# Two graph layers on one core: shorter column sums for places 4 to 6, statistics moved, one more split unit

**Profiler page.** The page is one execution under the profiler, slowest core; times in us unless marked ns, Lnnn a source line. Parts: engine busy times, 40 slices in busy tenths (PEclk is TensorE's granted clock), DMA queues, the critical chain, the costliest instruction groups (busy, mean ns, idle before and its releaser), DMA issues.

```text
span 578.0 us, 6582 instructions
## 1 busy us (share of the span) xinstructions
PE 527.9 (91%) x1992; PEld 355.2 (61%) x1992; DVE 448.4 (78%) x827; ACT 311.4 (54%) x522; POOL 100.6 (17%) x116
## 2 busy tenths in 40 slices
PE   0855998999959999999999999898999999999997
PEld 0322443444434666767777778675788788887785
DVE  2567787888879567957678989887888888888885
ACT  3355223230004429455577768785666767677673
POOL 0000000000000000015466666888000000000000
PEclk9976999999989999999999999999999999999999
DMA  8999999999967976500000000008899999999931
GB/s 337 430 414 428 422 415 418 391 402 391 423 258 255 358 296 255 219 2 2 0 2 1 2 0 2 0 23 303 322 372 376 359 366 392 384 359 399 381 149 30
DMA packets 27533, 149.36 MB, mean 258 GB/s; under 512 B 2880, under 2 KB 7152, under 8 KB 14448
## 3 DMA queue, kind: packets, MB, share of 16 engines
q1 hardware_dynamic: 22752, 145.76, 63.8%
q10 hardware_dynamic: 4752, 3.24, 1.8%
HBM read 146.90 MB, written 2.10 MB: 258 GB/s over the span
## 4 chain that ended last, share of the span: by engine, by line
PE 61%; DMA 11%; DVE 11%; POOL 7%; issue 4%; ACT 3%; SPq 1%; POOLq 0%; DVEq 0%; ACTq 0%
PE ps L1353 18%; PE ps L1258 14%; PE ps L1359 10%; DMA slots<-adj 5%; DMA strips<-adj_t 5%; PE ps L1336 4%; PE ps L1238 4%; POOL accs L597 4%; PE ps L1240 4%; PE ps L1239 3%; POOL accs L599 2%; DVE slot_r L1043 2%; DVE accs L1137 1%; DMA slots<-adj_h 1%; POOL mixed_lo L608 1%
## 5 line engine op out<-in xcount | busy, mean ns | idle before, releaser
L1147 DVE TENSOR_TENSOR adj_lo<-units,adj_hi 128x2048 fp32r<-128x2048 f32 x64 | 149.3, 2337 | 31.5 <-ACT adj_hi L785 31.4
L785 ACT ACTIVATE adj_hi<-units 128x2048 fp32r<-128x2048 f32 x64 | 122.7, 1922 | 53.9 <-PE ps L1359 53.9
L1258 PE MATMUL ps<-strips,feat 128*128 128x512 f32 x248 | 119.4, 629 | 25.5 <-ACT feat L646 23.3
L1353 PE MATMUL ps<-adj_hi,mixed_hi 128*128 128x512 f32 x256 | 100.8, 394 | 2.4 <-ACT adj_hi L785 2.4
L1258 PEld LDWEIGHTS ps<-strips,feat 128*128 128x128 f32 x248 | 49.3, 203 | 85.9 <-issue 76.6
L1353 PE MATMUL ps<-adj_hi,mixed_lo 128*128 128x512 f32 x256 | 99.9, 390 | 0.0
L597 POOL TENSOR_TENSOR accs<-accs,prods 128x512 f32<-128x512 f32 x32 | 45.3, 1417 | 296.8 <-DVE accs L1137 296.8
L774 ACT ACTIVATE prods<-ps,node 128x128 f32<-128x128 f32 x256 | 69.8, 388 | 15.8 <-PE ps L1240 14.9
L1359 PE MATMUL ps<-adj_lo,mixed_hi 128*128 128x512 f32 x256 | 71.0, 399 | 1.4 <-DVE adj_lo L1147 1.3
L939 DVE TENSOR_TENSOR part<-part,strips 128x3072 f32<-128x3072 f32 (+6 forms) x26 | 56.4, 2168 | 1.6 <-DMA strips<-adj_t 0.3
L1353 PEld LDWEIGHTS ps<-adj_hi,mixed_hi 128*128 128x128 f32 x256 | 48.1, 188 | 13.4 <-ACT adj_hi L785 3.3
(11 more groups left out here) (124 smaller groups left out, 622.8 us busy)
## 6 DMA issues: line engine op xcount, KB each, us to landing
units<-adj_u SPq DMA_DIRECT2D x64, 1024.0 KB, 6.8
slots<-adj_h SPq DMA_DIRECT2D x26, 512.0 KB, 14.7
slots<-adj_u SPq DMA_DIRECT2D x12, 1024.0 KB, 10.7
slots<-adj SPq DMA_DIRECT2D x4, 2048.0 KB, 17.2
strips<-adj_t SPq DMA_DIRECT2D x5, 1536.0 KB, 14.8
strips<-adj_t SPq DMA_DIRECT2D x3, 1792.0 KB, 20.9
strips<-adj_t SPq DMA_DIRECT2D x4, 1280.0 KB, 17.3
slots<-adj SPq DMA_DIRECT2D x4, 1024.0 KB, 21.2
```

Source lines behind the costliest of these rows:

```text
L785: nc.scalar.activation(adj_hi[u % 2][:, :], unit[u], ACT.Copy).then_inc(s_hi, 1)
L1147: nc.vector.tensor_tensor(adj_lo[u % 2][:, :], unit[u], adj_hi[u % 2][:, :].bitcast(F32), ALU.subtract).then_inc(s_lo, 1)
L1258: return nc.tensor.matmul(dst, feat[:, k, :], chunk_of(k, c), start=start, stop=False)
L1353: nc.tensor.matmul(out_bank[h][:, :], m, adj_hi[u % 2][:, j * CH:(j + 1) * CH], start=False, stop=False)
```

**Old kernel.**

- time, median of 3: 581.24 us (580.19 to 582.10)
- time of the profiled execution: 579.81 us
- its span: 578.0 us
- TensorE matmul busy: 527.9 us (91%)
- VectorE busy: 448.4 us (78%)
- ScalarE busy: 311.4 us (54%)
- HBM read: 146.90 MB
- granted TensorE clock, mean: 0.979

**Reference program.**

```python
def reference(x, adj, W, W1, W2, b):               # x 4096 x 128, adj 4096 x 4096, float32
    h = relu(layernorm(x))
    d = adj.sum(axis=1) ** -0.5
    x = x + ((adj * d[:, None] * d[None, :]) @ h) @ W.T
    h = relu(layernorm(x))
    node = h @ W1                                   # 4096 x 16
    hw = einsum('nc,kcf->nkf', h, W2)
    y = adj @ einsum('nk,nkf->nf', node, hw) + node @ b
    return x + relu(y)
```

**Patch.**

`kept(q)` is how many panel units beyond its own a place holds ahead of its column sum. It was 2 for places 1 to 3 and 3 for the rest, cut at the end of the matrix; it becomes 2, 2, 2, 2, 1, 0 for places 1 to 6. Places 4 to 6 get a far part of one chunk (512 columns) for ScalarE instead, and the units (7, 4), (7, 5), (7, 6), which place 7 multiplies, are loaded for place 7. The third part of x is loaded ahead of place 4 and its statistics stand between the column sums and the degrees of place 4; the splits of small weights go to place 6. Unit (5, 2) is multiplied as split numbers like three others of place 5, and the order of low parts and column sums in places 5 and 6 follows from it.

```diff
-FAR_SLOT = {1: 4, 2: 1, 3: 1}
+FAR_SLOT = {1: 4, 2: 1, 3: 1, 4: 8, 5: 10, 6: 11}

 def kept(q):
-    return 2 if q in FAR_SLOT else E
+    return max(min(2, 6 - q), 0)

-AGAIN = {4: (4, 1), 5: (5, 2), 6: (6, 3)}
+AGAIN = {4: [(4, 1)], 5: [(5, 2)], 6: [(6, 3)], 7: [(7, 4), (7, 5), (7, 6)]}

-CUT = {5: (2, 3, 4), 6: (2, 3, 4, 5), 7: (2, 3, 4, 5, 6)}
+CUT = {5: (1, 2, 3, 4), 6: (2, 3, 4, 5), 7: (2, 3, 4, 5, 6)}

-HIGH_AT = [12, 14, 16, 18, 20, 12] + [18, 20, 14, 16, 12, 14, 16, 12] + [0, 2, 4, 6, 8, 10, 0, 2, 4, 6]
+HIGH_AT = [12, 14, 16, 18, 20, 12, 14, 16] + [18, 20, 12, 14, 16, 12, 14, 16] + [0, 2, 4, 6, 8, 10, 0, 2, 4, 6]
...
             load_strips(3 * G + HG, 4 * G)
+            load_x(2)

             sp.wait_ge(s_natsum, 4 * G)
             sp.wait_ge(s_step, 3 * G)
             load_panel(4, 0)
+            load_far(4, 0, HG)
             load_again(4)
             load_strips(4 * G, 4 * G + HG)
             load_panel(4, 1)
-            load_x(2)
+            load_far(4, HG, G)
             load_strips(4 * G + HG, 5 * G)
             for q in range(5, NC):
...
                 load_panel(q)
-                if q in AGAIN:
+
+                sp.wait_ge(s_natsum, q * G)
+                if q in FAR_SLOT:
+                    load_far(q)
+                if q < NM:
                     load_again(q)
-                if q < NM:
                     load_strips(q * G, (q + 1) * G)
                 else:
                     load_last_rows()
+                    load_again(q)
                 load_last_units(q - 1)
...
             def half_high_part(n):
                 used = half_used(n)
+                p, c, j = HALVES[n]
+                if (p, c + 1) in AGAIN[p]:
+                    act.wait_ge(s_again[p], 16 * len(AGAIN[p]))
...
             for q in HALVED:
                 for h in sums_of(q):
                     column_sum(q, h)
+
+                    if (q, h) == (4, 0):
+                        some_stats(2, 0, 6)
+                    if (q, h) == (4, 1):
+                        stats_x(2, 6)
                     degrees(q, h)
...
-                if q == 4:
-                    weights_low()
-                    stats_x(2)
-                    scales_x(2)
             column_sum(NM - 2, None)
+            scales_x(2)
             degrees(NM - 2, None)
             for q in range(NM - 2, NM):
...
-                half_low_parts(first, first + 5)
+                ahead = 1 if q + 1 < NM else 3
+                half_low_parts(first, end - ahead)
                 column_sum(q + 1, None)
                 if q + 1 == NM:
+                    weights_low()
                     degrees(NM, None)
-                half_low_parts(first + 5, end)
+                half_low_parts(end - ahead, end)
                 if q + 1 < NM:
                     degrees(q + 1, None)
```

More of the change, by code:

```diff
@@ L129, in two_graph_layers @@
         ln = sb("ln", [P, T, 2])
-        natsum = sb("natsum", [P, 4, G])
+        natsum = sb("natsum", [P, NM, G])
         rows = sb("rows", [P, T])
@@ L500, in load_again @@
             def load_again(p):
-                slot, (p, q) = slots[:, UNIT_SLOT[AGAIN[p]], :], AGAIN[p]
-                sp.dma_start(slot, unit_source(group_at(p), group_at(q))).then_inc(s_again[p], 16)
+                for unit_at in AGAIN[p]:
+                    sp.dma_start(slots[:, UNIT_SLOT[unit_at], :],
+                                 unit_source(group_at(p), group_at(unit_at[1]))).then_inc(s_again[p], 16)
             def load_unit(u, c):
@@ L712, in _ @@
                 features_high(q)
-                if q == 6:
-                    act.wait_ge(s_again[q], 16)
                 first, end = halves_of(q)
@@ L908, in ln_scales, with some_stats, stats_x @@
                                                       op0=ALU.mult, op1=ALU.mult)
-            def stats_x(lot):
+            def some_stats(lot, first, end):
                 a, b_ = X_LOTS[lot]
                 dve.wait_ge(s_x[lot], 16)
-                for t in range(a, b_):
+                for t in range(a + first, min(a + end, b_)):
                     v.inc(nc.vector.bn_stats(stats[:, t, :], tile(xs, t)))
+            def stats_x(lot, first=0):
+                a, b_ = X_LOTS[lot]
+                some_stats(lot, first, b_ - a)
                 v.wait(dve)
@@ L1273, in _ @@
                 for i, c in enumerate(chunks):
-                    if t == 0 and (p, c + 1) in AGAIN.values():
+                    if t == 0 and (p, c + 1) in AGAIN.get(p, ()):
                         pe.wait_ge(s_again[p], 16)
```

**Outcome.** Run time went down by 1.2%.

The changed kernel took 574.79 us (median of 4 runs, 573.52 to 575.56) against 581.67 us before: a ratio of 0.9879 with a 95% interval of 0.9846 to 0.9913, so 7.0 us less (5.1 to 9.0). The profiled execution took 573.52 us and was the fastest of the four; its span is 571.7 us.

What follows compares the result with a forecast made beforehand. TensorE was taken to bound the kernel up to 222 us, with DMA full beside it and one large hole at place 5's row sums; 6.1 + 2.4 + 0.7 - 1.0 = 8.2 us less gave 573.0 us, range 570.0 to 578.0.

Steps and rivals of the forecast that it cites:

- The stall, 6.1 us taken off whole: At place 5's row sums: VectorE's column sum ready some 8 us sooner, so TensorE's whole 6.1 us wait goes.
- The clock behind it, 2.4 us: Ten microseconds behind place 5's stall, clock at 0.76 of full speed: about 2.4 us lost, all counted as regained.
- The fourth split unit, 0.7 us: Place 5's products: four products of two 0.436 us instructions become four of three 0.23 us, 0.7 us less.
- 1 us for the wait before place 6: Sixth and seventh halves of place 5, ahead of place 6's column sum, wait for TensorE's first halves: 1 us lost.
- The 3.1 MB more, counted as nothing: Three units loaded again for place 7: 8 us of transfer at 386 GB/s, expected to cost nothing.
- x's load, without a term in the sum: x's earlier part in the full queue: not in the sum, named only in the slower case, making places 4 to 7 late.
- this one hole: TensorE's 6.09 us wait at place 5's row sums, called the one large gap up to the 222nd microsecond.
- The strongest way to the other side: Places 4 to 7 late: 8 us of transfer on TensorE's path plus 2 us of new stalls, 583 us; slower given 0.05.
- the largest of its terms: In the slower case, all 8 us of the extra transfer land on TensorE's path.
- the sum of 8.2 us: Total predicted gain: 6.1 + 2.4 + 0.7 - 1.0 us.

**Why the prediction was right.**

The main cause of the gain is that VectorE's column sum for place 5, from which TensorE makes that place's row sums, no longer comes late. Before, TensorE stood 6.09 us for it and ran slowly behind it; after, the sum is ready at 163.0 us and TensorE asks at 164.03. From there to the first products of place 6 the changed kernel needs 8.3 us less: 6.09 us of idle and 2.65 us of slow clock are gone, and the fourth split unit with its wait gives 0.4 us back. In the two traces all of the gain lies in that stretch; the measured times differ by 7.0 us (5.1 to 9.0; 581.67 to 574.79 us). The prediction named this, 573.0 us with a range of 570.0 to 578.0.

- **The stall, 6.1 us taken off whole.** Right: it is zero after. The prediction had the sum ready some 8 us sooner; it was ready 6.5 us sooner, since part of the moved work now stands in place 4, in front of the strips of that place, and the sum started 3.95 us sooner and not 6. That was enough by one microsecond. What removed the stall is mostly the work that was moved, and for a smaller part the shorter sum: with the moves alone the kernel took 0.9895 of the time before (6.1 us less), with the far parts and shorter sums alone 0.9962 (2.2 us less), and with all but the moves 0.9978. In that last kernel the statistics and weight splits stood in front of the sum again, and the stall was 3.56 us.
- **The clock behind it, 2.4 us.** Right in kind, a little small. Before, the granted clock was 0.76 in 170 to 180 us, and the row sums with the ten product instructions behind them took 7.84 us (169.53 to 177.37) against 5.2 at the full clock: 2.65 us. The experiments add that this part does not shrink in step with the stall. After 3.57 us of idle it was 3.0 us and after 3.56 us it was 3.5 us; after 1.73 and after 1.64 us it was 1.7 us each (eight instructions in 5.38 us for 3.68, six in 4.52 for 2.82). With the far parts alone 2.5 of the 6.1 us of idle went, and the stretch to place 6 became only 2.2 us shorter, of 8.7 us lost there. Each of these prices is from one execution.
- **The fourth split unit, 0.7 us, against 1 us for the wait before place 6.** Both terms were right in the trace: the wait is 0.92 us of idle, and the products save 0.7. With what the row sums and the instructions behind them take longer after an idle, the net is a loss of 0.4 us: from place 5's row sums to place 6's first products it took 27.66 us with the unit and 27.22 us without it. In the total no difference can be told: with the unit multiplied as float32 again the kernel took 0.9871 of the time before (0.9852 to 0.9889), with it 0.9879 (0.9846 to 0.9913). Two of its halves need buffers that TensorE frees only after its first split products (ScalarE waits 6.19 us for that), and they stand in VectorE's order ahead of place 6's column sum. A float32 product of 512 columns takes 0.87 us and three split ones 0.69, so splitting saves about a fifth of this product. The Trainium skill, page "FP8 and Floating Point Precision", section "TensorE Precision Notes", says that true float32 takes four passes through the array; the trace agrees, as 0.87 us is nearly four times the 0.23 us of one split product.
- **The 3.1 MB more, counted as nothing.** Right. HBM read went from 146.90 to 150.04 MB, the DMA engines are 0.97 busy in 170 to 180 us where they were 0.24, and place 7 starts 7.7 us earlier. The far parts alone, with the same extra bytes, made the kernel 2.2 us faster, as much as the stretch behind place 5's stall became shorter.
- **x's load, without a term in the sum.** That was missed. Put ahead of place 4's half panels in a full queue it delays them: VectorE waited 2.23 us for one and TensorE reached place 5's sums 0.6 us later than before, part of which is older than place 4 (0.2 us by 125 us). With the moves alone it was worse, 1.73 us of idle at place 4, since there a fourth half panel has to be added; loading x behind those half panels removed that stall, and a stall of 1.64 us came at place 4's second row sums. With the far parts and the moves together only 0.25 us of idle is left there in the trace, and the clock does not fall: the late products of the eighth chunk start at 245.51 us before, 240.94 with the moves alone and 237.76 with all of the change. The times do not show this as clearly: 0.9895 (0.9878 to 0.9911) with the moves alone and 0.9879 (0.9846 to 0.9913) with all, and the profiled execution of the moves alone was the slowest of its four, that of the change the fastest. That the far parts add to the moves is seen in one trace each and is not shown in the total.

The prediction also called TensorE nearly free of gaps up to 222 us apart from this one hole. The page before has 8, 5 and 5 tenths in the second to fourth slices; these are nearly the same after (7, 4 and 5), so the sum did not suffer.

The strongest way to the other side, 583 us because all of the extra transfer lands on TensorE's path, did not come: the largest of its terms was not there at all. From the sum of 8.2 us the traces kept 7.75 at the start of the last part of the kernel (245.51 to 237.76 us); the rest went in the profiled execution in one fall of the clock to 0.91 over 357 to 377 us, in work that the change does not touch. Three of the seven kernels' profiled executions have that fall, and they need 333.9 to 335.1 us for this last part where the other four, the kernel before among them, need 332.3 to 332.5. The other three executions of the changed kernel took 0.8 to 2.1 us longer than the profiled one, at a mean granted clock of 0.974 to 0.976 against its 0.982, so the clock stood low for longer in them. Where was not traced, so whether that is why the median gained 7 and not 8 stays open.

**What to carry to other kernels.**

An engine that stands once in a long stretch is stopped by everything that its supplier does in front of the one result, also by small work that nobody needs yet: list what stands ahead of it there before shortening the result itself. Count a stall of TensorE as its length and the slow stretch behind it, and take it away whole, since here 1.7 us of idle still cost 3.4 in one execution. When a load goes forward in a full queue, look at what it now stands in front of; and a cheaper product whose operands have to be made by the late engine may give nothing.

**What the hardware showed.**

A short idle can cost more than itself, and not each time. The same 0.92 us of idle at place 6's row sums was followed by a granted clock of 1.00 in the changed kernel and, with the moves undone, by 0.62 and 0.53 in 194 to 198 us (that is, most of it at 1.2 GHz instead of 2.4), and from the row sums to place 6's first products it took 6.7 us (193.10 to 199.81) instead of 5.1 (186.59 to 191.69). The Trainium skill, page "TensorE: Matmul & The Clock Gate", section "What's actually happening", says that the monitor that sets this clock looks at activity in a window that runs free of the kernel; that is in line with the same idle being punished once and not the other time. Whether it is the cause no run here separates.
